# Loading the first half of x on two queues, and moving a weight product behind the second half's transposes

**Profiler page.** One profiled execution on the slowest core, in us unless ns is written; L12 is line 12 of the kernel. 1 busy time (PEld: TensorE's weight loads), 2 busy tenths in 40 slices (PEclk: granted clock), 3 DMA queues, 4 the chain that ended last, 5 costly groups with the idle time before them and its releaser, 6 DMA issues.

```text
span 151.9 us, 3827 instructions
## 1 busy us (share of the span) xinstructions
PE 144.1 (95%) x1427; PEld 123.7 (81%) x1427; DVE 102.9 (68%) x260; ACT 78.0 (51%) x176; POOL 74.3 (49%) x111
## 2 busy tenths in 40 slices
PE   6989989869999999999999999999999999999893
PEld 2458959758988989989877988988889988989792
DVE  0569985799857768769746675767577478649721
ACT  0687588615546455454637334443447977159200
POOL 3307462799210899997999967115510133010000
PEclk9999999999999999999999999999999999999999
DMA  4999747899996698733333100210011100030011
GB/s 112 356 307 360 262 124 180 305 231 231 223 212 146 202 259 200 262 132 132 131 130 136 59 0 0 63 35 15 15 30 30 35 2 0 4 101 35 0 69 69
DMA packets 11882, 19.73 MB, mean 130 GB/s; under 512 B 1972, under 2 KB 8820, under 8 KB 11608
## 3 DMA queue, kind: packets, MB, share of 16 engines
q1 hardware_dynamic: 11128, 18.53, 42.9%
q10 hardware_dynamic: 704, 0.90, 2.1%
q0 software_dynamic: 32, 0.07, 0.1%
HBM read 12.15 MB, written 0.92 MB: 86 GB/s over the span
## 4 chain that ended last, share of the span: by engine, by line
PE 71%; DVE 13%; DMA 4%; ACT 4%; issue 3%; POOL 2%; SPq 1%; ACTq 0%; DVEq 0%
PE bank L1069 12%; PE bank L1085 10%; PE bank L1161 7%; PE bank L1351 7%; PE bank L1308 7%; PE bank L1199 5%; DMA wk_s<-wk 4%; PE bank L1369 4%; PE bank L1188 4%; PE bank L1362 3%; DVE nmax L849 3%; PE bank L1177 3%; PE bank L1207 2%; POOL part_s L410 2%; PE bank L1297 2%
## 5 line engine op out<-in xcount | busy, mean ns | idle before, releaser
L557 ACT ACTIVATE pt_s<-bank 112x448 f32<-112x448 f32 x32 | 16.5, 542 | 15.8 <-PE bank L1188 15.7
L849 DVE TENSOR_REDUCE nmax<-bank 112x4 f32<-112x448 f32 x32 | 18.3, 615 | 0.4 <-PE bank L1177 0.4
L456 POOL TENSOR_TENSOR x_s<-x_s,b_s 112x256 f32<-112x256 f32 x8 | 5.8, 728 | 21.7 <-DVE x_s L927 16.2
L371 POOL TENSOR_SCALAR low_s<-w_s,thr 128x512 f32<-128x512 f32 x8 | 12.6, 1581 | 5.3 <-DMA k_st<-part_s 5.3
L689 DVE BATCH_NORM_STATS2 stats<-x_s 112x6 f32<-112x256 f32 x24 | 9.6, 422 | 6.1 <-DMA x_s<-x 5.6
L372 POOL TENSOR_SCALAR w_s<-w_s,thr 128x512 f32<-128x512 f32 x8 | 12.6, 1571 | 0.0
L410 POOL TENSOR_TENSOR part_s<-rest_s,part_s 128x448 bf16<-128x448 f32 x8 | 8.3, 1038 | 8.3 <-ACT part_s L479 8.3
L1161 PE MATMUL bank<-k_st,q_st 96*112 96x112 bf16 x128 | 11.9, 215 | 0.4 <-issue 0.4
L1308 PE MATMUL bank<-p2t_s,ctx_r 125*128 125x112 f32 x96 | 12.0, 275 | 0.0
L1161 PE MATMUL bank<-q_st,k_st 96*112 96x112 bf16 x128 | 11.9, 215 | 0.0
L1188 PE MATMUL bank<-ms_s,sel_s 128*112 128x112 bf16 x128 | 11.9, 215 | 0.0
(11 more groups left out here) (138 smaller groups left out, 366.0 us busy)
## 6 DMA issues: line engine op xcount, KB each, us to landing
ctx_t<-ctx_cols SPq DMA_DIRECT2D x4, 750.0 KB, 17.8
ctx_r<-ctx_rows SPq DMA_DIRECT2D x4, 750.0 KB
w_s<-w_t SPq DMA_DIRECT2D x2, 1024.0 KB, 8.4
q_st<-part_s SPq DMA_DIRECT2D x12, 112.0 KB, 4.1
k_st<-part_s SPq DMA_DIRECT2D x12, 112.0 KB, 3.6
q_st<-part_s SPq DMA_DIRECT2D x6, 224.0 KB, 5.6
k_st<-part_s SPq DMA_DIRECT2D x6, 224.0 KB, 7.2
x_s<-x SPq DMA_DIRECT2D x2, 448.0 KB, 6.5
```

The costliest lines, as they stand in the source:

```text
L371: pool.tensor_scalar(low_s[:, c % 2, :], wf[:, sl], thr[:, 2, i:i + 1], None, ALU.is_lt).then_inc(low_ok, 1)
L557: act.activation(pt_s[:, g, :, :], banks[2 + g % 2][0:S, 0:GH * S].rearrange("p (h s) -> p h s", h=GH), ACT.Exp, scale=DH ** -0.5).then_in ...
L849: dve.tensor_reduce(nmax[:, b % 2, GH * g:GH * g + GH], banks[score_bank(b, g)][0:S, 0:GH * S].rearrange("p (h s) -> p h s", h=GH), AX.X, ...
```

**Timings so far.**

| what | value |
|---|---|
| median of three runs | 154.06 us |
| the profiled execution's own time | 153.75 us |
| its span in the trace | 151.9 us |
| granted TensorE clock over the span | 1.0 of full speed |
| TensorE busy | 144.1 us (95%) |
| VectorE busy | 102.9 us (68%) |
| ScalarE busy | 78.0 us (51%) |
| GpSimd busy | 74.3 us (49%) |
| chain that ended last, by engine | PE 71%, DVE 13%, DMA 4%, ACT 4%, issue 3%, POOL 2% |

**Task.**

```python
x = x + attn(layernorm(x), w_qkv, b_qkv, w_out, b_out)            # 16 heads of 16, band mask
x = x + xattn(layernorm(x), ctx, ctx, mask, Wq, Wk, Wv)           # one head of 256
x = x + ffn(layernorm(x), W1, b1, W2, b2)                         # 256 -> 1024 -> 256, ternary W

# inside xattn
q = query @ Wq.T;  k = ctx @ Wk.T
dot = (q @ k.T) / sqrt(256)
```

**Change tried.** The load of the first four batches (112 partitions, 448 KB) is cut into two of 56 partitions: SyncE issues one, ScalarE the other, ahead of its weights. SyncE then loads the second four batches before Wq and Wk. Both halves of the product of Wq and Wk are formed after the transposes of half 1, in one bank, and ScalarE copies them out in one instruction.

```diff
-        WA_BANK = (4, 6)
+        WA = 6
...
-            for h in range(HALVES):
-                sp.dma_start(x_s[:, HB * h:HB * h + HB, :],
-                             x[:, HB * h:HB * h + HB, :]).then_inc(ld_x[h], 16)
-                if h == 0:
-                    for w, src in ((wq_s, wq), (wk_s, wk)):
-                        sp.dma_start(w[:], src).then_inc(ld_wa, 16)
+            sp.dma_start(x_s[0:S // 2, 0:HB, :], x[0:S // 2, 0:HB, :]).then_inc(ld_x[0], 16)
+            sp.dma_start(x_s[:, HB:B, :], x[:, HB:B, :]).then_inc(ld_x[1], 16)
+            for w, src in ((wq_s, wq), (wk_s, wk)):
+                sp.dma_start(w[:], src).then_inc(ld_wa, 16)
...
+            act.dma_start(x_s[S // 2:S, 0:HB, :], x[S // 2:S, 0:HB, :]).then_inc(ld_x[0], 16)
             for blk, done in ((0, ld_q), (1, ld_k)):
                 act.dma_start(wqkv_s[:, blk], w_qkv[blk]).then_inc(done, 16)
...
-            def weights_out(m):
-                act.wait_ge(wa_p, m + 1)
-                act.copy(wa_s[:, m, :], banks[WA_BANK[m]][:, 0:D]).then_inc(wa_ok, 1)
+            def weights_out():
+                act.wait_ge(wa_p, KD)
+                act.copy(wa_s[:], banks[WA][:].rearrange("p (k d) -> p k d", k=KD)).then_inc(wa_ok, 1)
...
             weight_high(3)
-            weights_out(0)
             act.wait_ge(ld_v, 32)
...
             rows_out(1)
-            weights_out(1)
+            weights_out()
...
-            dve.wait_ge(ld_x[0], 16)
+            dve.wait_ge(ld_x[0], 32)
...
                 if n == 6:
-                    pe.wait_ge(wa_ok, KD)
+                    pe.wait_ge(wa_ok, 1)
...
-                split_over_k(banks[WA_BANK[m]][:, 0:D], lambda k: wq_s[:, k, P * m:P * m + P],
+                split_over_k(banks[WA][:, D * m:D * m + D], lambda k: wq_s[:, k, P * m:P * m + P],
                              lambda k: wk_s[:, k, :]).then_inc(wa_p, 1)
...
             keep_warm(WARM, AO)
-            pe.wait_ge(ld_wa, 32)
-            query_key_weights(0)
             pe.wait_ge(ld_eye, 16)
...
-            pe.wait_ge(wa_ok, 1)
             for b in range(HB):
                 value_rows(b)
             rows_to_columns(1, 0, xnp_ok)
             pe.wait_ge(r1_ok, 3)
-            query_key_weights(1)
+            pe.wait_ge(ld_wa, 32)
+            for m in range(KD):
+                query_key_weights(m)
```

**Effect.** Change in run time: +1.1%.

The changed kernel took 155.84 us, the median of 20 executions (154.78 to 156.91), beside 154.05 us for the kernel before (20 executions). The ratio is 1.0106 with a 95% interval of 1.0078 to 1.0134: about 1.6 us slower by the ratio and 1.8 us by the medians, clear of the noise, and outside the predicted range on the slow side. The span of the profiled execution grew from 151.9 to 154.7 us.

A forecast was written before the change was run, and what follows sets the result against it. The start waits for x, then a chain of short steps runs to the first scores; TensorE sets the pace from about 33 us. Gain 0.3 less 0.1 us, perhaps a little more: 153.7 us, range 152.9 to 154.6.

The forecast's parts named there:

- what the beginning gains or loses reaches the end: Whole kernel: short steps chain to the first scores, TensorE sets the pace from about 33 us, so early gains should last.
- the root 0.5 us earlier: ScalarE's root at 7.41 us, after the first query weights' cast: 0.5 us earlier, though those weights queue behind half of x.
- a gain of 0.3 us: First remainder, at 14.09 us before: only some 0.3 us earlier, as first parts follow the value weights' cast.
- x 1.4 us sooner: Load of the first four batches, 448 KB on two queues: landing about 1.4 us sooner, estimated from bytes moved per slice.
- The transposes 0.7 us sooner without the first weight product: TensorE's transposes near the start: can gain some 0.7 us with the first weight product out of the way.
- The new wait on the value bias: Value weights' cast, at 11.68 us before: waits for the bias, landing about 12.4 us instead of about 11.1 us.
- The weight product behind half 1's transposes, 0.1 us: Before 21.23 us: second product slightly overruns TensorE's 0.69 us idle time, doubled copy delays the table load; 0.1 us charged.
- perhaps a little more: In the sum: an unsized extra gain where the value bias lands sooner.

**Why the prediction was wrong.**

The prediction was 153.7 us (152.9 to 154.6), a little faster than the kernel before; 155.84 us was measured, beside 154.05 us.

**The main cause.** The first query weights arrived 1.52 us later, at 7.26 for 5.74 us, and held up the first normalisation by 0.99 us (9.61 for 8.62 us). ScalarE casts them before it takes the root of the variance that the normalisation needs, and GpSimd forms their low parts behind the cast. They were late because of two parts of the change together: half of x in front of them on ScalarE's queue, and the second four batches of x (448 KB) directly behind the other half on SyncE's queue. Between 4 and 5 us ScalarE's queue moved 0.02 MB beside SyncE's 0.31 MB. With Wq and Wk put back ahead of the second four batches, and nothing else undone, the weights came at 6.08 us and the kernel took 153.98 us, 0.999 of the kernel before (0.9959 to 1.0022). With the split undone and the new order kept it was 1.0016 (0.9982 to 1.0049). Both intervals reach 1; the change's own is 1.0078 to 1.0134. The prediction was right that what the beginning gains or loses reaches the end: with the clock held up by more warming matmuls, the first row maxima of self-attention were 0.97 us late and the kernel took 1.4 us longer.

**The step that failed: the root 0.5 us earlier.** The prediction put ScalarE's root of the variance 0.5 us earlier and took a gain of 0.3 us from it. It saw that the weights would queue behind half of x, but left out the order of SyncE's loads and so made their delay far too small. The root came 0.47 us later instead. A second 0.52 us was not foreseen at all: GpSimd's low parts, late with the weights, ran beside VectorE's root step, the square of four numbers on each partition, which took 0.68 us in place of 0.16 us and ended 0.03 us behind them. It is the same wherever the two met: with Wq and Wk put back in front the step took 0.36 us and ended at 7.99 us, the low parts at 7.97 us; where the low parts were over before it, as in the kernel before, it took 0.16 us. The Trainium skill, "SBUF — State Buffer", section "Who interferes with whom", says that a VectorE instruction with two SBUF inputs contends with a GpSimd instruction that reads SBUF; these rows agree, since this step is a product of two SBUF operands. They do not show that the second operand is what matters: in the kernel before, a VectorE step with one SBUF operand took 0.75 us in place of 0.16 us beside GpSimd's next low parts (12.86 to 14.15 us):

```profile
13.43 0.75 DVE L770 TENSOR_SCALAR var<-mv 112x4 f32<-112x4 f32 x1
```

In sum the normalisation came 0.99 us later, where a gain was forecast. No run took the root ahead of the casts, which these rows suggest as a remedy.

**x 1.4 us sooner.** The first four batches of x were to land 1.4 us sooner on two queues. They came 0.31 us sooner. By 5.5 us the two queues had moved 0.94 MB in the changed kernel and 1.01 MB before: the second queue brought no more bytes, it only changed which came first. The Trainium skill, "DMA: Bandwidth & Descriptors", section "Rules for kernel authors", advises against two transfers for disjoint partition halves, since they share the same engines; these bytes agree. x did come sooner with the split and the old order of SyncE's loads, by 0.15 us (5.41 us) in one kernel and by 0.70 us (4.86 us) in another, with the same loads; neither was clearly faster, at 0.9998 (0.9974 to 1.0022) and 0.999 (0.9959 to 1.0022) of the kernel before.

**The transposes 0.7 us sooner without the first weight product.** They were not held by it. With the product moved alone they began at 9.24 us, 9.17 us before, because TensorE waited there for the normalised rows.

**The clock was not in the sum.** Taking the first weight product away from the front left TensorE idle from 7.93 to 10.17 us, and in 11 of 20 executions the clock fell behind it; those were about 1.3 us longer than the others. In the profiled one it was 0.50, or 1.2 GHz, from 13 to 15 us. With ten more warming matmuls the clock stayed in all 6 executions, and the kernel still took 155.40 us, ratio 1.0079 (1.0053 to 1.0106). So the clock adds to the loss, and the larger part is the late start: 1.0 us by the change's own executions with a full clock, 1.4 us by the kernel with more warming matmuls, of 1.8 us between the medians.

**The new wait on the value bias.** The prediction had the cast of the value weights wait for their bias, which it put at 12.4 us. This wait did not come about. The bias was issued at 3.86 us and took 7.2 us, so it landed at 11.1 us as before, and the cast of the value weights ran straight behind the two casts before it. Nor does the first remainder, VectorE's first step on the query block, hang on that cast: before, it started at 14.09 us straight behind VectorE's step at 13.43 us, the last of its statistics of half 1 (the second four batches), with no wait for the first part. So its time follows the normalisation, 0.98 us late in the change.

**The weight product behind half 1's transposes, 0.1 us.** The prediction charged 0.1 us for the product that overruns TensorE's idle time and for the copy that delays the table load. With the product moved alone, the first part of half 1 came 0.31 us later and the ratio was 1.0019 (0.9986 to 1.0052). That bears the charge out, and with the clock held up by more warming matmuls the copy again waited for nothing. The cost grew where TensorE was late already: in the profiled execution of the change, ScalarE waited 1.16 us for the product, and a delay of 1.16 us at the rows' cast became 2.64 us at the first part. The first row maxima were then 2.07 us late.

**The sum.** 0.3 less 0.1 us from 154.06 us gives 153.86 us, not 153.7 us; the rest had only "perhaps a little more" behind it.

**What to carry to other kernels.**

When a load is split over two queues, follow what each queue carries next: the pieces at risk are those that now stand second, and here how late they were changed with what the other queue moved beside them. Read the first consumers in program order, since here a cast waiting for weights held back a root that had its data. Before moving filler work away from TensorE, look at the gap that it leaves in front of the next dependent matmul.

**What the runs showed of the hardware.**

The share that two queues get of the same engines can be far from even: 87 packets and 0.31 MB on one against 16 packets and 0.02 MB on the other in one microsecond, 122 against 74 packets when only the load behind the first one was exchanged. What in the engines or in the issue decides this was not tried. The clock's fall was not the same in every execution of one kernel: with 3.48 us of idle TensorE before the transposes it fell in 4 of 6, with 2.24 us in 11 of 20, with 1.45 us in 2 of 12, with 1.31 us in 4 of 12, with 1.30 us in 2 of 12, with 0.64 us in none of 6. The idle time is read from one profile of each kernel, and the counts are small. A short VectorE step beside GpSimd's low parts ended within 0.03 us of the end of GpSimd's instruction: of 0.16 us by itself, it took 0.68, 0.69, 0.36 and 0.36 us in four kernels.
